# A routed feed-forward and attention kernel: rows turned two slots ahead, attention work reordered and part of it put on GpSimd

## What was changed

In the feed-forward slots the rows are turned two slots ahead in place of one (bx has two buffers), and their rounding and remainder come after the rounding and remainder of the turned gelu. The row of ones for the bias is no longer a column of the stored rows: it is written into bx once, so that a row of the table is 128 words in place of 129. In attention, for most batches, the combination, the norm and the gating are put at other places between the maxima. The subtraction of the mean and scaling in two norms (`att_apply`, `pre_apply`) and the addition of the rotation go from VectorE to GpSimd, while VectorE writes the rounded rotation straight from the two products, without the copy. The difference of the two best logits (gap) comes last in the gating. TensorE gets two small additions of filler matmuls. The diff leaves out four hunks that only shift the column of the row's number.

```diff
...
 ROOM = TILES * P + P
 SPARE = (EXPERTS - 1) * P
 SROWS = EXPERTS * ROOM + SPARE
-ROW = D + 1
+ROW = D
 KEY = 256
 ORDERS = 2 * EXPERTS
 XB, YB, PB = 8, 4, 4
...
 def g_bank_before(n):
     earlier = [m for m in range(n) if g_bank(m) == g_bank(n)]
     return earlier[-1] + 1 if earlier else 0
+
+
+def rows_in(phase, s):
+    early = EARLY[phase]
+    if s == early - 2:
+        return ()
+    rows = (early, early + 1) if s == early - 1 else (s + 2,)
+    return tuple(i for i in rows if i < SLOTS)
 
 
 def scattered_of(phase, blocks, s):
...
         sel_raw = stage[:, 4096:6144]
         wa_raw = stage[:, 6144:6912]
         y_end = stage[:, 4096:6144].rearrange("p (b k t d) -> p b k t d", b=BATCH // 2, k=PICKS, t=BT)
-        bx = sb("bx", [P, 2, P], F32R)
-        bx_hi, bx_lo = bx[:, 0, :], bx[:, 1, :]
+        bx = sb("bx", [P, 2, 2, P], F32R)
+        bx_hi, bx_lo = bx[:, 0, :, :], bx[:, 1, :, :]
         bg_hi = ring_hi[:, 2048:3072].rearrange("p (s c n) -> p s c n", s=2, c=CH)
         bg_lo = ring_hi[:, 3072:4096].rearrange("p (s c n) -> p s c n", s=2, c=CH)
 
...
                 gp.tensor_tensor(prstd[:, i % 2, :], prstd[:, i % 2, :], neg_half[:, 0:BT], ALU.pow)\
                     .then_inc(post_rstd, 1)
 
+            def att_apply(b):
+                gp.wait_ge(att_norm[2], 2 * b + 2)
+                gp.wait_ge(a_xt_filled, b)
+                for t in range(BT):
+                    op = gp.tensor_scalar(xn[:, t, :], x_tok[:, b * BT + t, :], mv[:, t, 0:1], rstd[:, t:t + 1],
+                                          ALU.subtract, ALU.mult)
+                op.then_inc(a_ln_done, 1)
+
+            def pre_apply(u):
+                first, many = unit_tiles(u)
+                gp.wait_ge(rstd_ready, 2 * u + 2)
+                for c in range(first, first + many):
+                    op = gp.tensor_scalar(rows1[:, c, 0:D], x_tok[:, c, :], fmv[:, c, 0:1], frstd[:, c:c + 1],
+                                          ALU.subtract, ALU.mult)
+                op.then_inc(ln_done, 1)
+
             def gate_exp(phase):
                 gp.wait_ge(gap_ready, FIRST_UNIT if phase == 0 else UNITS)
                 gp.tensor_tensor(e2[:, :], euler[:, :], gap[:, :], ALU.pow).then_inc(e2_ready, 1)
...
                                  bet.unsqueeze(1).broadcast_to([P, GT, D]), ALU.add).then_inc(beta_added, 1)
 
             def low_rotated(b, p):
+                gp.wait_ge(sin_done, b + 1)
+                if b:
+                    gp.wait_ge(rot_ready, b)
+                gp.tensor_tensor(rot, t_cos, t_sin, ALU.add).then_inc(rot_sum, 1)
+                gp.wait_ge(rot_sum, b + 1)
                 gp.wait_ge(rot_hi_done, b + 1)
                 gp.tensor_tensor(rot_lo[:, p, :, :], rot, rot_hi[:, p, :, :].bitcast(F32),
                                  ALU.subtract).then_inc(rot_ready, 1)
...
             def scatter_y(n):
                 gp.wait_ge(y_done, n + 1)
                 gp.indirect_dma_start(
-                    expert_y, bass.IndirectOffsetOnAxis(ap=x_row(n, slice(D, D + 1)).bitcast(U32), axis=0),
+                    expert_y, bass.IndirectOffsetOnAxis(ap=x_row(n, slice(D - 1, D)).bitcast(U32), axis=0),
                     y_rows[:, n % YB, :], None).then_inc(y_scattered[n % YB], 16)
 
             def beside_first(i):
...
 
                 if b >= 2:
                     second_ids(PAIRS + b - 2)
+                if b >= 1 and norm:
+                    post_rstd_of(b + 3)
+                    att_rstd(b + 3)
+                    att_apply(b + 3)
                 if b == BATCH - 1:
                     scatter(PAIRS + b - 3, 0, 1)
-                elif b >= 3:
-                    scatter(PAIRS + b - 3, 0)
                 if b >= 1:
                     pre_rstd(FIRST_UNIT + b - 1)
                 if more:
                     low_rotated(b + 2, p)
-                if norm:
+                if 3 <= b < BATCH - 1:
+                    scatter(PAIRS + b - 3, 0)
+                if b >= 1:
+                    pre_apply(FIRST_UNIT + b - 1)
+                if b == 0:
                     post_rstd_of(b + 3)
                     att_rstd(b + 3)
+                    att_apply(b + 3)
                 if 3 <= b < BATCH - 1:
                     scatter(PAIRS + b - 3, 1)
 
...
             for u in (0, FIRST_UNIT):
                 gp.memset(chosen[:, sum_before(u), :].bitcast(F32), 0.0).then_inc(consts_set, 1)
             gp.memset(order[:, 0, 0:EXPERTS], 0.0).then_inc(consts_set, 1)
-            gp.memset(rows1[:, :, D:D + 1], 1.0).then_inc(consts_set, 1)
+            gp.memset(bx_hi.bitcast(F32), 1.0).then_inc(consts_set, 1)
+            gp.memset(bx_lo.bitcast(F32), 0.0).then_inc(consts_set, 1)
             gp.memset(shift.bitcast(F32), 0.0).then_inc(shift_zeroed, 1)
             gp.wait_ge(const_loaded, 32)
             gp.tensor_copy(rows1[:, :, ROW:ROW + 1].bitcast(U32), ids_sb[:, 0, :].unsqueeze(2)).then_inc(ids_set, 1)
...
                 o = ps[:, H_BANK, :]
                 hi = w1_hi[:, bass.ds(e, 1), :].rearrange("p a n -> p (a n)")
                 lo = w1_lo[:, bass.ds(e, 1), :].rearrange("p a n -> p (a n)")
-                pe.matmul(o, bx_hi, hi, start=True, stop=False)
-                pe.matmul(o, bx_hi, lo, start=False, stop=False)
-                pe.matmul(o, bx_lo, hi, start=False, stop=True).then_inc(h_filled, 1)
+                pe.matmul(o, bx_hi[:, n % 2, :], hi, start=True, stop=False)
+                pe.matmul(o, bx_hi[:, n % 2, :], lo, start=False, stop=False)
+                pe.matmul(o, bx_lo[:, n % 2, :], hi, start=False, stop=True).then_inc(h_filled, 1)
 
             def turn_g(n):
 
...
                     if s == 0 and phase == 0:
                         pe.wait_ge(w_split, 5)
                         turn_rows(n0)
+                        turn_rows(n0 + 1)
                         pe.wait_ge(w_split, EXPERTS)
                         ones_busy(Y_BANK, 4)
                         pe.wait_ge(w_split, EXPERTS)
                         pe.wait_ge(b_steps, 3)
                         pe.wait_ge(b1_moved, 16 * 2 * EXPERTS)
+                    if s == 0 and phase == 1:
+                        turn_rows(n0 + 1)
                     if s < SLOTS:
                         up(n0 + s, experts[s])
-                    if s + 1 < SLOTS:
-                        turn_rows(n0 + s + 1)
+                    for i in rows_in(phase, s)[0:1]:
+                        turn_rows(n0 + i)
                     if phase == 1:
                         amid_second(s)
                     if phase == 0 and s < 3:
...
                         turn_g(n0 + s - 1)
                     if s >= 2:
                         down(n0 + s - 2, experts[s - 2])
+                    for i in rows_in(phase, s)[1:2]:
+                        turn_rows(n0 + i)
                     if s + 2 < SLOTS:
                         load_expert(s + 2)
                     if phase == 0:
...
                 if last:
                     keep_busy(Y_BANK, 2)
                     router(FIRST_UNIT + b - 2)
+                elif b == 1:
+                    scores_owned(b + 1, 5)
+                    keep_busy(2 * (5 % MAX_BUF), 4)
                 elif b >= 2:
                     scores_owned(b + 1, 5)
                     keep_busy(2 * (5 % MAX_BUF), 2)
...
                     qk(b + 2, p)
                 step(b, p, 5, place_next)
                 if project_next:
+                    if b:
+                        scores_owned(b + 1, 6)
+                        keep_busy(2 * (6 % MAX_BUF), 2)
                     qk_swapped(b + 2, p)
                 if tail and not last:
                     pe.wait_ge(att_done, b + 1)
...
 
             def rows_high(n):
                 act.wait_ge(bx_filled, n + 1)
-                if n >= 1:
-                    act.wait_ge(h_filled, n)
-                act.activation(bx_hi, ps[:, X_BANK, 0:P], ACT.Copy).then_inc(bx_hi_done, 1)
+                if n >= 2:
+                    act.wait_ge(h_filled, n - 1)
+                act.activation(bx_hi[0:P - 1, n % 2, :], ps[0:P - 1, X_BANK, 0:P], ACT.Copy).then_inc(bx_hi_done, 1)
 
             def pick(n):
 
...
                 n0 = phase * SLOTS
                 if phase == 0:
                     rows_high(n0)
+                    rows_high(n0 + 1)
                     pick(n0)
+                else:
+                    rows_high(n0 + 1)
                 for s in range(SLOTS + 1):
                     if s < SLOTS:
                         gelu(n0 + s)
-                    if s + 1 < SLOTS:
+                    if s + 1 == EARLY[phase]:
                         rows_high(n0 + s + 1)
-                        pick(n0 + s + 1)
                     if s >= 1:
                         g_high(n0 + s - 1)
+                    for i in rows_in(phase, s)[-1:]:
+                        rows_high(n0 + i)
+                    if s + 1 < SLOTS:
+                        pick(n0 + s + 1)
                     if phase == 0:
```

(62 more changed lines are left out.)

## What the kernel has to compute

```python
x = L0_attn_x                                   # (8, 256, 128) float32
x = x + 0.5 * ffn(layernorm(x))
x = x + attn(layernorm(x))
x = x + 0.5 * ffn(layernorm(x))

def attn(x):                                    # 16 heads of 8
    q, k, v = heads(x @ w_q.T), heads(x @ w_k.T), heads(x @ w_v.T)
    q, k = rope(q), rope(k)                     # rotated in pairs
    att = softmax(einsum('bqhd,bkhd->bhqk', q, k) / sqrt(8))
    return einsum('bhqk,bkhd->bqhd', att, v).reshape(b, s, 128) @ w_o.T

def ffn(x):                                     # 8 experts, hidden 512
    top2_vals, top2_idx = top_k(x @ Wg + bg, 2)
    scores = softmax(top2_vals)
    h = gelu(x @ W1[e] + b1[e])                 # for every expert e
    y = h @ W2[e] + b2[e]
    out = sum of y over the two chosen experts, weighted by scores
    return layernorm(x + out) * gamma + beta
```

## Baseline

| what | value |
|---|---|
| time, median of 3 runs | 510.92 us (504.57 to 513.42) |
| the profiled execution | 514.97 us, span 513.2 us |
| TensorE (PE) busy | 422.6 us, 82% |
| VectorE (DVE) busy | 355.2 us, 69% |
| ScalarE (ACT) busy | 257.2 us, 50% |
| GpSimd (POOL) busy | 209.3 us, 41% |
| mean granted TensorE clock | 0.89 |
| attention | roughly from 165 to 345 us |
| up, gelu and down slots | roughly from 54 to 160 and from 350 to 487 us |

### One profiled run, no edit

The page is one execution under the profiler, slowest core; times in us unless marked ns, Lnnn a source line. Parts: engine busy times, 40 slices in busy tenths (PEclk is TensorE's granted clock), DMA queues, the critical chain, the costliest instruction groups (busy, mean ns, idle before and its releaser), DMA issues. The chain is left out here.

```text
span 513.2 us, 10269 instructions
## 1 busy us (share of the span) xinstructions
PE 422.6 (82%) x3166; PEld 333.9 (65%) x3166; DVE 355.2 (69%) x1149; ACT 257.2 (50%) x518; POOL 209.3 (41%) x269
## 2 busy tenths in 40 slices
PE   5846758999899988989988988987988789999910
PEld 4532547888699865666665666655577578888710
DVE  4777243555976878899999999772355555558856
ACT  2422234866466553756556565744544356665500
POOL 4463743785455221121224334051036447535431
PEclk9755778999999997999899999987789879999965
DMA  9610721113111019940000000010111112132231
GB/s 296 227 42 23 212 62 47 47 53 103 43 52 33 25 55 291 308 147 20 23 12 11 13 10 22 3 32 12 42 32 53 42 43 58 50 97 68 88 109 42
DMA packets 33203, 37.81 MB, mean 74 GB/s; under 512 B 5504, under 2 KB 28032, under 8 KB 32752
## 3 DMA queue, kind: packets, MB, share of 16 engines
q1 hardware_dynamic: 28144, 27.36, 18.1%
q0 software_dynamic: 4544, 9.35, 5.4%
q10 hardware_dynamic: 464, 0.44, 0.3%
HBM read 26.71 MB, written 20.36 MB: 92 GB/s over the span
## 5 line engine op out<-in xcount | busy, mean ns | idle before, releaser
L1247 ACT ACTIVATE stage<-ps 128x512 f32<-128x512 f32 x78 | 46.6, 598 | 87.7 <-PE ps L768 73.0
L1838 DVE TENSOR_REDUCE mx<-ps 128x4 f32<-128x1024 f32 x64 | 77.3, 1214 | 7.1 <-PE ps L888 7.0
L1724 DVE TENSOR_TENSOR ring_hi<-ps,ring_hi 128x512 fp32r<-128x512 f32 x78 | 53.9, 690 | 40.7 <-ACT ring_hi L1254 34.4
L1302 ACT ACTIVATE stage<-ps 128x1024 f32<-128x1024 f32 x64 | 65.5, 1023 | 29.5 <-PE ps L899 28.6
L793 PE MATMUL ps<-w_hl,ring_hi 128*128 x234 | 68.6, 361 | 12.1 <-DVE ring_hi L1724 5.7
L502 POOL DMA_INDIRECT sorted_x<-rows,place_at x32 | 31.7, 990 | 77.6 <-DVE place_at L1542 56.3
L794 PE MATMUL ps<-w_hl,ring_hi 128*128 x312 | 62.4, 241 | 0.0
L521 POOL DMA_INDIRECT expert_y<-stage,arena x39 | 38.7, 993 | 50.9 <-DVE stage L1732 46.1
L521 POOL DMA_INDIRECT expert_y<-stage x39 | 39.0, 1000 | 50.0 <-DVE stage L1732 48.1
L793 PEld LDWEIGHTS ps<-w_hl,ring_hi 128*128 128x128 f32 x234 | 46.6, 199 | 18.8 <-issue 17.6
L1718 DVE TENSOR_TENSOR bx<-ps,bx 128x128 fp32r<-128x128 f32 x78 | 22.5, 288 | 50.5 <-ACT bx L1229 37.8
(11 more groups left out here) (204 smaller groups left out, 1033.5 us busy)
## 6 DMA issues: line engine op xcount, KB each, us to landing
sorted_x<-fill SPq DMA_DIRECT2D x8, 1096.5 KB, 18.3
stage<-w SPq DMA_DIRECT2D x16, 256.0 KB, 6.3
y_got<-expert_y SPq DMA_DIRECT2D x24, 128.0 KB, 2.3
stage<-sorted_x SPq DMA_DIRECT2D x39, 64.5 KB
arena<-sorted_x SPq DMA_DIRECT2D x39, 64.5 KB
x_tok<-x SPq DMA_DIRECT2D x4, 256.0 KB, 5.1
sorted_x<-rows,place_at POOLq DMA_INDIRECT x64
stage<-sel SPq DMA_DIRECT2D x1, 1024.0 KB
```

The costliest lines, as they stand in the source:

```text
L1247: act.activation(g_full[:, s, :], ps[:, H_BANK, :], ACT.Gelu).then_inc(g_done, 1)
L1302: act.activation(prob[:, 2 * v:2 * v + 2, :], ps[:, at:at + 2, :], ACT.Exp, scale=SCALE)\
L1724: vec.tensor_tensor(bg_lo[:, s, :, :].rearrange("p c n -> p (c n)"), ps[:, g_bank(n), :], bg_hi[:, s, :, :].rearrange("p c n -> p (c n)"). ...
L1838: vec.tensor_reduce(mx[:, t, :].rearrange("p (r g j) -> p r j g", r=2, g=2)[:, pair, 2 * jp:2 * jp + 2, :], ps[:, at:at + 2, :].rearrange( ...
```

## Expected

It took attention as bound by VectorE and TensorE together and TensorE as nearly saturated in the slots. From 510.9 us it took 8.5 us for attention and 2.5 us for the slots: 500 us, range 491 to 509.

## Timing with the edit

The kernel now needs 4.7% more time.

The changed kernel took 533.75 us (median of 10 runs, 529.5 to 537.74), the kernel before beside it 510.79 us: a ratio of 1.047, with a 95% interval of 1.043 to 1.052. The forecast was 500 us. The medians are 23 us apart and the two profiled executions only 17.5 us, because the one of the kernel before (514.97 us) was the longest of its ten.

A forecast was written before the change was run, and what follows sets the result against it.

The forecast's parts named there:

- Rows turned two slots ahead remove most of the idle time ahead of the up product, about 2.5 us less over both stages: Expert slots: most of 9.2 us idle ahead of the up product goes, part stays; about 2.5 us less over both stages.
- the turned gelu as the next wait: Expert slots: after the earlier turning of rows, the wait for the turned gelu keeps part of the idle time.
- Attention is bound by VectorE and TensorE together; VectorE gives away 1.6 us a batch and attention takes 8 to 9 us less: Attention: each engine busy about 161 of 180 us; 9.8 us leaves VectorE over six batches; 8 to 9 us less after fillers.
- GpSimd holds some VectorE operations; half of the gap's gain is lost: Attention: more GpSimd work, a 1.3 us operation a batch and four applies, holds VectorE and costs half the gap's gain.
- Putting gap last takes away its 1 us: Attention: gap takes 1.19 us beside a GpSimd operation; last, it saves about 1 us a batch in five batches.
- Filler matmuls, counted as a small cost: Attention: the added filler matmuls are already counted in the 8 to 9 us less, with no size of their own.
- The strongest way to the other side, named as attention growing by 6 us: GpSimd work holds VectorE and rotated keys come later: attention grows 6 us, slots give 2 us, ending at 515 us.

## Looking back

### Why the prediction was wrong

**Main cause.** The forecast was 500 us, and the kernel took 533.75 us, 4.7% more than before. Most of the loss is in the expert slots. With the rows turned two slots ahead, the single PSUM bank for turned rows ties three engines into a loop: TensorE turns the gelu, ScalarE rounds it, VectorE forms its remainder, then the sum of the output rows, then the remainder of the turned rows; TensorE may turn the next rows only when that is done, and the next turned gelu stands behind them. The loop takes 2.79 us a slot where a slot took 2.50 us, and TensorE waits there for about 0.3 us in 41 of the 78 slots. Turning round two lines on VectorE, so that the remainder comes ahead of the sum, brought the slot to 2.46 us and the kernel from 1.047 to 1.018 of the kernel before. Leaving VectorE as it was and letting TensorE turn the rows behind the turned gelu brought it to 2.43 us and 1.015. Putting the rows back to one slot ahead gave 2.49 us and 1.010; the slot part alone in the old kernel gave 2.79 us and 1.030.

**"Rows turned two slots ahead remove most of the idle time ahead of the up product, about 2.5 us less over both stages": the step that failed.** Its first half came true, 9.2 us of idle time ahead of the up product became 0.5. But the prediction looked only at the wait that the change takes away. bx got a second buffer and the PSUM bank in front of it did not, so the next wait was on that bank. It was to be read from the diff: VectorE's remainder of the rows moved from the head of its slot to behind the remainder of the turned gelu and the sum, while the turning that needs the bank stayed right behind the up product. The prediction named the turned gelu as the next wait; the runs showed the turned rows, with 35.1 us of waiting for that remainder. In place of 2.5 us less it was some 3 to 3.7% more, 15 to 19 us.

**"Attention is bound by VectorE and TensorE together; VectorE gives away 1.6 us a batch and attention takes 8 to 9 us less": wrong in size and in sign.** This step failed too. VectorE did give its work away: from the first to the last exponential it was busy for 139.2 us after the change, where it had been 152.2, about as much less as was forecast. But it became idle time: ahead of the maxima 7.1 us before, 22.1 us after, ended by TensorE's scores. TensorE was busy for 160.5 us there, before for 159.1, and the stretch took 182.8 us, before 180.9. So what failed is that less work for VectorE makes attention shorter. With the slots put back, the kernel with the new attention was 1.010 of the one before (1.001 to 1.020), in place of the 8 to 9 us less an estimated 5 us more. From the 1st to the 39th exponential, the kernels with the old order took 104.4 to 105.6 us and those with the new one and its fillers 107.3 to 108.1 us; up to the last exponential the two groups overlap (174.1 to 180.9 and 178.3 to 183.9 us). Which chain sets the pace of the new order was not isolated and stays open; that the new order, and not the work on GpSimd, costs the 1% is suggested by the kernel before with that work alone moved, 1.001 (0.998 to 1.004).

**"GpSimd holds some VectorE operations; half of the gap's gain is lost": right mechanism, but it depends on the order.** With the work moved and the old order kept, VectorE gave away 10.6 us over the span and its busy time fell by 4.3 us, so more than half came back. The conversion of 128x4 beside a GpSimd operation rose from 0.17 to 0.87 us on average in attention, the weighting of the y rows from 0.55 to 0.77 us. In the changed kernel with its new order the conversion took 0.18 us as before, so hardly any of this loss was there. GpSimd was held in turn in both kernels: its new addition took 1.79 us beside an addition of VectorE, the subtraction of the same size behind it 1.27 us. The Trainium skill says, in "SBUF — State Buffer", section "Who interferes with whom", that the two engines share a port pair which the first one holds for its whole instruction, and that copies and casts of VectorE, and its operations with two inputs in SBUF, can be held by it. The trace agrees: the gap ended 0.01 us and the conversion 0.03 us after the GpSimd operation that had begun before them.

**"Putting gap last takes away its 1 us": right.** The gap went from 0.98 us on average to 0.21 us. No time is seen to come of it, as VectorE's idle time ahead of the maxima grew by more.

**Filler matmuls, counted as a small cost: probably a gain.** Without them the kernel with the slots put back went from 1.010 (1.001 to 1.020) to 1.020 (1.014 to 1.027). The intervals overlap, but the granted clock of the middle of attention was 0.91 in place of 0.99, which is more time at the lower of the two levels, 1.2 GHz in place of 2.4, and from the 1st to the 39th exponential TensorE was busy for 100.5 us in place of 95.3. That fits what the Trainium skill says in "TensorE: Matmul & The Clock Gate", section "What's actually happening": activity is what releases the clock.

**The strongest way to the other side, named as attention growing by 6 us: not what happened.** The estimated 5 us that attention lost come near that figure, but not by the way named: the work on GpSimd alone left the time as it was, 1.001. The slots, which were to give 2 us, lost 15 to 19. The prediction looked for the danger in GpSimd, and the danger lay in the order of the slots.

### What to carry to other kernels

When a change runs a producer further ahead, follow every buffer on its way, not only the one that was doubled: the one that stayed single becomes the next wait, and here it cost most because its release stood, in VectorE's order, behind work that itself waits for a product that TensorE makes only after filling that buffer. Write down the loop of releases over all engines for one period and add it up before believing that an engine near saturation stays so; here the loop of 2.78 us was the measured 2.79 us a slot. Work moved from VectorE to GpSimd is worth the difference of two busy times only if the operations beside it do not stop for it, and only if VectorE sets the pace; both can be read from the trace of before, in tiny operations that last a microsecond and in idle times ahead of the longest group.

### What was not expected of the hardware

A conversion of 128x4 on VectorE, with one input, is held as fully by a GpSimd operation as an operation with two inputs: 1.04 us in place of 0.17, ending 0.03 us after GpSimd's. An addition of 128x512 that takes VectorE 0.69 us takes GpSimd 1.28 us when alone and 1.79 us when VectorE's own addition of that size runs beside it; the subtraction of the mean with scaling of 128x128 takes 0.35 to 0.38 us on VectorE and 0.80 us on GpSimd. With fourteen filler matmuls of 128x512 more in attention the granted clock over 140 us was 0.99 in place of 0.91, in one trace each. A second bank for the turned rows, which would also break the loop, was not tried.
